# Causal mask of the diagonal score blocks: from GpSimd on the probabilities to TensorE on the scores

## The edit

On diagonal steps each score's matmul is left open, and two bf16 matmuls of 64 rows accumulate -1e30 onto future keys in the same bank, 64 queries each; the score is announced after the second. `weigh` waits for the exponentials alone, and `hide_future` is gone with its semaphore.

```diff
@@ score
-                nc.tensor.matmul(psum[:, bank[e], 0:TB - skip],
-                                 Ks[rows, g % 2, s // SUB, slot, (s % SUB) * P:(s % SUB + 1) * P],
-                                 Qs[rows, tb, slot, skip:TB], start=True, stop=True).then_inc(scores_ready, 1)
+                diag = s >= SUB * tb
+                mm = nc.tensor.matmul(psum[:, bank[e], 0:TB - skip],
+                                      Ks[rows, g % 2, s // SUB, slot, (s % SUB) * P:(s % SUB + 1) * P],
+                                      Qs[rows, tb, slot, skip:TB], start=True, stop=not diag)
+                for part in range(2 if diag else 0):
+                    all_rows, queries = slice(HALF * (j % 2), HALF * (j % 2 + 1)), slice(HALF * part, HALF * (part + 1))
+                    mm = nc.tensor.matmul(psum[:, bank[e], queries], mask_cols[all_rows, part], mask_rows[all_rows, part, queries],
+                                          start=False, stop=part == 1)
+                mm.then_inc(scores_ready, 1)
@@ weigh
-                if s >= SUB * tb:
-                    pe.wait_ge(masked, SUB * (NT * g + tb) + s - SUB * tb + 1)
-                else:
-                    pe.wait_ge(exp_done, 4 * n + 4 + SLOTS)
+                pe.wait_ge(exp_done, 4 * n + 4 + SLOTS)
@@ gpsimd
-            def hide_future(n):
-
-                first = 4 * n % PSLOTS
-                pool.wait_ge(exp_done, 4 * n + 4 + SLOTS)
-                nc.gpsimd.affine_select(probs[:, first:first + 4, 0:P], probs[:, first:first + 4, 0:P],
-                                        pattern=[[0, 4], [1, P]], compare_op=ALU.is_ge, fill=0.0, base=0,
-                                        channel_multiplier=-1).then_inc(masked, 1)
...
-                if s >= SUB * tb:
-                    hide_future(n)
```

More of the change, by code:

```diff
@@ L230, in attention @@
         exp_done = sem("exp_done")
-        masked = sem("masked")
         pv_done = sem("pv_done")
```

## What the kernel has to compute

```python
q, k, v = split(x @ W_attn + b_attn)            # 16 heads of 16
att = einsum('bhtd,bhsd->bhts', q, k) / sqrt(16)
att = att + (alibi + causal) * slopes           # causal: -inf where key > query
att = softmax(att, axis=-1)
y = einsum('bhts,bhsd->bhtd', att, v)
x = layernorm(x + y @ W_proj + b_proj)
x = layernorm(x + ffn(x))
```

## Where the time went without the edit

| | us |
|---|---|
| median of 3 runs | 2295.42 |
| lowest and highest | 2292.9, 2297.32 |
| the profiled execution's own time | 2294.18 |
| its span in the profile | 2292.5 |
| TensorE matmuls, busy | 2233.8 (97%) |
| VectorE, busy | 1712.8 (75%) |
| ScalarE, busy | 1452.6 (63%) |
| GpSimd, busy | 231.4 (10%) |
| `hide_future`, 128 instructions | 83.3 |

### Its profile

The page is one execution under the profiler, slowest core; times in us unless marked ns, Lnnn a source line. Parts: engine busy times, 40 slices in busy tenths (PEclk is TensorE's granted clock), DMA queues, the critical chain, the costliest instruction groups (busy, mean ns, idle before and its releaser), DMA issues. The chain is left out here.

```text
span 2292.5 us, 36677 instructions
## 1 busy us (share of the span) xinstructions
PE 2233.8 (97%) x13794; PEld 1252.6 (55%) x13794; DVE 1712.8 (75%) x2851; ACT 1452.6 (63%) x2851; POOL 231.4 (10%) x382
## 2 busy tenths in 40 slices
PE   6999999999999999999999999998999999999998
PEld 3444444444444444444444444433888888888887
DVE  3878999998899998999998899972543643643642
ACT  3337888787788786778877788887443443443442
POOL 4441000101000001010011100010000000000000
PEclk9999999999999998999998999998999999999999
DMA  7753000007100012000013200013100100100000
GB/s 219 244 177 90 13 13 13 19 25 252 49 20 21 15 37 61 24 24 18 18 42 104 90 6 6 6 57 127 57 10 27 37 9 27 37 9 27 9 10 10
DMA packets 72867, 118.03 MB, mean 51 GB/s; under 512 B 11745, under 2 KB 37089, under 8 KB 72497
## 3 DMA queue, kind: packets, MB, share of 16 engines
q1 hardware_dynamic: 63232, 102.68, 14.4%
q10 hardware_dynamic: 7440, 12.85, 1.7%
q0 software_dynamic: 2048, 0.56, 0.1%
HBM read 79.84 MB, written 48.30 MB: 56 GB/s over the span
## 5 line engine op out<-in xcount | busy, mean ns | idle before, releaser
L634 DVE TENSOR_REDUCE x<-psum 128x1 f32<-128x512 f32 (+3 forms) x2176 | 1311.5, 667 | 163.1 <-PE psum L423 88.9
L600 ACT ACTIVATE probs<-psum 128x512 f32<-128x512 f32 (+3 forms) x2304 | 1115.1, 573 | 295.3 <-PE psum L445 288.6
L445 PE MATMUL psum<-Qs,Ks 54*128 54x512 f32 (+3 forms) x2304 | 826.6, 448 | 3.1 <-ACT w_early L564 1.4
L420 PE MATMUL psum<-Ks,Qs 52*128 52x512 f32 (+3 forms) x2304 | 751.4, 420 | 6.4 <-DVE x L634 3.1
L445 PEld LDWEIGHTS psum<-Qs,Ks 54*128 54x128 f32 x2304 | 379.5, 188 | 578.9 <-ACT probs L600 545.0
L465 PE MATMUL y_psum<-probs,Vs 128*32 128x512 f32 (+3 forms) x4608 | 583.9, 579 | 10.7 <-POOL probs L696 9.3
L420 PEld LDWEIGHTS psum<-Ks,Qs 52*128 52x128 f32 x2304 | 374.6, 188 | 83.1 <-DVE x L634 57.4
L987 PE MATMUL hid_psum<-hid_hi,Ks 128*128 128x512 f32 x1024 | 403.1, 394 | 0.0
L987 PE MATMUL hid_psum<-hid_lo,Ks 128*128 128x512 f32 x1024 | 401.3, 392 | 0.0
L1133 DVE TENSOR_TENSOR hid_lo<-full_f,hid_hi 128x512 fp32r<-128x512 f32 x192 | 135.9, 708 | 260.8 <-ACT hid_hi L1062 259.8
L1060 ACT ACTIVATE full_f<-hid_psum,scales 128x512 f32<-128x512 f32 x128 | 88.0, 688 | 303.2 <-PE hid_psum L987 303.1
(11 more groups left out here) (104 smaller groups left out, 1128.1 us busy)
## 6 DMA issues: line engine op xcount, KB each, us to landing
parts_dram<-w_early SPq DMA_DIRECT2D x32, 512.0 KB, 3.8
Ks<-parts_dram SPq DMA_DIRECT2D x192, 64.0 KB, 2.8
Qs<-parts_dram SPq DMA_DIRECT2D x144, 64.0 KB
yT_dram<-acc ACTq DMA_DIRECT2D x32, 256.0 KB, 2.6
Ks<-ffn_w_copy_dram SPq DMA_DIRECT2D x16, 512.0 KB, 11.3
Vs<-v_ones_dram SPq DMA_DIRECT2D x24, 256.0 KB, 2.9
yT<-yT_dram SPq DMA_DIRECT2D x32, 128.0 KB
sums<-yT_dram SPq DMA_DIRECT2D x32, 128.0 KB
```

Source lines behind the costliest of these rows:

```text
L420: mm = nc.tensor.matmul(psum[:, r % RINGS, at:at + w], Qs[rows, tb, slot, u * P:(u + 1) * P], Ks[rows, g % 2, c, slot, 0:w], start=True, s ...
L445: nc.tensor.matmul(psum[:, bank[e], 0:TB - skip], Ks[rows, g % 2, s // SUB, slot, (s % SUB) * P:(s % SUB + 1) * P], Qs[rows, tb, slot, ski ...
L600: nc.scalar.activation(probs[:, e % PSLOTS, 0:TB - skip], psum[:, bank[e], 0:TB - skip], ACT.Exp).then_inc(exp_done, 1)
L634: nc.vector.reduce_max(chunk_max[:, tb, half, slots[0]:slots[-1] + 1, u, c], psum[:, r % RINGS].rearrange("p (s k) -> p s k", s=len(slots) ...
```

## Forecast, written ahead of the run

TensorE, running its queue in order, was taken to set the pace, though not by columns alone. 2295 + 38 for the pairs - 26 given back = 2307 us, between 2275 and 2338 us 8 times in 10.

## Timing with the edit

The kernel needs nearly the same time, 0.36% less.

| | before | after |
|---|---|---|
| median of 10 runs, us | 2296.12 (2292.9 to 2304.21) | 2290.26 (2285.04 to 2292.61) |
| the profiled execution, us | 2294.18 | 2288.85 |
| its span, us | 2292.5 | 2287.1 |
| its mean granted clock of TensorE | 0.981 | 0.992 |
| end of attention in the profile, us | 1587.93 | 1588.09 |

By the medians the kernel is 5.9 us or 0.26% faster; the ratio as estimated from the runs is 0.9964, with a 95% interval of 0.9948 to 0.998. The end of attention is taken as the start of ScalarE's copy of the last tile's sums, which waits for the last weighted sum. In the two profiled executions attention took as long as before; all of the gain lies behind it.

What follows compares the result with a forecast made beforehand.

Steps and rivals of the forecast that it cites:

- the price of the pairs: On TensorE in attention's diagonal steps: 512 added pairs of mask matmuls at 0.075 us each cost 38 us.
- The feared loss of overlap: On TensorE's in-order queue: the next maxima product comes after the pair instead of starting beside the score; no separate size.
- the exponentials start later: In diagonal steps: each exponential starts later, as the pair must follow its score in the same half; no separate size.
- The gain inside attention: GpSimd's masking and the wait ahead of the weighted sums removed: of 16 + 14 us, about 26 us return.
- 16 us of waits: Ahead of the weighted sums: TensorE's weight loads sat idle 16.5 us for GpSimd's masking, counted as 16.
- two stretches at half clock: Behind long waits for GpSimd, at 880 to 900 and near 1240 us: lower clock lost some 7 us each, 14 together.

## Looking back

### Why the prediction was wrong

The prediction said slower, 2307 us, from two terms: 38 us for the 512 pairs of mask matmuls, and 26 us given back by GpSimd's waits and the clock behind them. Measured was 2290.26 us against 2296.12, 0.26% faster by the medians (ratio 0.9964, 0.9948 to 0.998). That lies inside the stated range of 2275 to 2338 us, but on the other side of no change.

**The main cause of the gain is the hand-over between attention and the feed-forward network, which the sum didn't have.** At the end of the attention block all engines meet. GpSimd's queue takes about 6 us to drain there, and with the masking on it, the draining began only with the last masking: 1586.7 to 1592.7 us, while the next to last engine was ready at 1589.1 us (ScalarE, 1588.9 + 0.15). TensorE was idle for 5.13 us, and its granted clock was 0.50 (1.2 GHz) from 1590 to 1600 us. With the change GpSimd's draining began at 1569.4 us already, TensorE's idle time was 1.49 us, its clock was 0.79 and 0.87 in the two halves of those 10 us, and the stretch from the end of attention to the end of the kernel went from 704.57 to 699.01 us: 3.64 of these 5.56 us are idle time, and the rest lies in the slower start behind it. Two runs show that this is the net gain. With the last four of 128 diagonal steps alone moved to TensorE the kernel took 2291.48 us (ratio to before 0.9977, 0.9954 to 0.9999), and that stretch 698.88 us. With the change made but these four put back on GpSimd it took 2295.32 us (ratio 0.9994, 0.9975 to 1.0012), and that stretch 704.49 us.

**The step that failed most by size is the price of the pairs.** Without any masking the kernel took 2268.53 us, so that the pairs cost 21.7 us (20.75 by the profiles' ends of attention), 0.042 us each, where the prediction had 0.075 us. That figure was a share of the busy time of the like matmuls of the maxima, called half of 0.22 us or somewhat less; half would have been 0.11 us, and 0.075 is a third. Busy time was a poor base: one mask matmul shows 0.2 us, but the two of a pair at 973.58 us start 0.04 us apart, and 103.8 us of busy time in all cost 21.7. The Trainium skill says of a matmul's end, on the page Perfetto Trace Analysis (Tensor Engine Instruction), that the profiler computes it from the instruction's size and a delay and doesn't observe it. No run here shows how far the ends are off, and products that overlap would make busy time exceed its price as well.

**The feared loss of overlap did not come.** The prediction took it that TensorE runs its queue in order, so that the next maxima product starts behind the pair instead of beside the score. In the trace after, a score and a maxima product still start at 975.30 and 975.31 us, in the two halves of the rows, and the pair follows at 975.59 us, although it stands ahead of that maxima product in the program. So the starts did not keep to the program's order across the halves, and the pair ran beside work of the other half. The Trainium skill, page TensorEngine Tiling (Array Packing), Key Properties, says that tiles of the array work independently and can run weight loads and matmuls in parallel; the 0.01 us between the two starts agrees. That the exponentials start later was right: with the pairs ScalarE was idle 295.6 us ahead of its exponentials, 103.4 of it for the pairs, and without any masking 276.9 us.

**The gain inside attention came, but 5 us smaller than forecast.** The prediction had 26 us, what it thought would return of 16 us of waits and 7 for each of two stretches at half clock behind a long wait. With no masking at all attention ended 20.6 us earlier, 12.0 of it in the two stretches, waits included, and the other 8.6 spread over single waits and the last tiles. The 16 us were idle time of the weight loads, which overlap the matmuls; in the kernel before, the matmuls of the weighted sums waited 9.3 us for GpSimd in all, in 11 waits (behind the bar: idle time, and what ended it):

```profile
L465 PE MATMUL y_psum<-probs,Vs 128*32 128x512 f32 (+3 forms) x4608 | 583.9, 579 | 10.7 <-POOL probs L696 9.3 <-ACT acc L589 1.0
```

With the pairs in place attention ended 0.16 us later than before: the two terms cancel.

In sum, by the profiles: +20.75 for the pairs, -20.59 for GpSimd's part in attention, -5.56 behind it, together -5.4 us, from 2292.5 to 2287.1. With the pairs' measured price alone put right the prediction's sum would have given about 2290 us, the time measured, but by luck: 5.4 us too much inside attention would have stood in for the 5.56 us at the hand-over.

What stays open: with GpSimd's masking and its waits kept beside the pairs the kernel took 2307.84 us, only 11.1 us more than before. At the same mean clock the runs of the two kernels lie 18 to 21 us apart, so the rest of the price came back as clock (0.985 on average against 0.979); why the clock fell less there wasn't tested. Why GpSimd's queue takes this long to drain wasn't tried either.

### What to carry to other kernels

Where a kernel has blocks at whose ends all engines meet, look at the queue instructions there: an engine with a long drain should have its last work well ahead of the end, and moving four steps off it was worth about as much here as moving all 128 (5.3 and 5.9 us). Don't price small added matmuls by their busy time; how far apart their starts lie in a stretch like the one they go into was nearer here (0.04 us, at 0.042 us a pair), though only this one case shows it. And when an engine leaves the critical path, sum what it releases at the ends of stages as well as in their middle.

### What the runs showed of the hardware

- GpSimd's drain at the end of the block took 5.98 us from the start of a last masking and 6.40 us from the start of another last instruction, and in both kernels ended 5.3 us after the end of that instruction. The drains of the others took 0.49 us on TensorE's load queue, 0.18 us on VectorE and 0.15 us on ScalarE.
- TensorE started a maxima product of one half of the rows (975.31 us) ahead of a pair of the other half (975.59 us) that stands before it in the program.
- A wait of 1.16 us of TensorE for GpSimd's masking at 880 us was followed by granted clocks of 0.63 and 0.51, and 6.0 us were lost there in all, waits included. Such stretches do not come in every execution: that of the kernel with both maskings had one at 890 us and none at 1260 us, that of the kernel with only the last tile on TensorE a third at 580 us.
- With these waits gone the times scatter less. Without them the ten runs of the kernel after spread over 7.6 us and those with only the last tile on GpSimd (four of the 128 waits) over 4.8; with them, the ten runs with both maskings spread over 22.4 us, and those with only the last tile on TensorE over 20.1. In 25 runs of the kernel before the mean granted clock went from 0.983 in the fastest (2290.42 us) to 0.972 in the slowest (2307.13 us), about 15 us for each 0.01.
